# Output projection of a fused attention and experts kernel: products of 512 columns in place of 256, with four weight steps held on chip

**Profile.** The page is one execution under the profiler, slowest core; times in us unless marked ns, Lnnn a source line. Parts: engine busy times, 40 slices in busy tenths (PEclk is TensorE's granted clock), DMA queues, the critical chain, the costliest instruction groups (busy, mean ns, idle before and its releaser), DMA issues.

```text
span 2538.2 us, 39295 instructions
## 1 busy us (share of the span) xinstructions
PE 2493.7 (98%) x13649; PEld 2214.3 (87%) x13649; DVE 1629.1 (64%) x1689; ACT 1320.7 (52%) x1499; POOL 674.5 (27%) x523
## 2 busy tenths in 40 slices
PE   7999999999999999999999999999999999999997
PEld 6888978898889988899888998889988889988896
DVE  7776897666666665666566666656666566656654
ACT  5566323554446644556445565445654456544554
POOL 3221122223322232322223222322223222323211
PEclk9999999999999999999999999999999999999999
DMA  8785854897668966779766797765986669866686
GB/s 278 260 301 193 240 189 162 257 306 228 191 224 254 312 215 217 228 234 295 239 228 204 227 316 249 224 217 197 311 277 191 224 217 284 276 217 228 207 268 162
DMA packets 151790, 605.74 MB, mean 239 GB/s; under 512 B 20592, under 2 KB 37040, under 8 KB 151216
## 3 DMA queue, kind: packets, MB, share of 16 engines
q1 hardware_dynamic: 116304, 518.91, 57.1%
q0 software_dynamic: 35424, 86.00, 16.5%
HBM read 520.89 MB, written 100.70 MB: 245 GB/s over the span
## 4 chain that ended last, share of the span: by engine, by line
PE 93%; DVE 3%; DMA 2%; ACT 1%; issue 1%; POOL 0%; SPq 0%; ACTq 0%; DVEq 0%; POOLq 0%
PE psA L1543 18%; PE psA L1545 18%; PE psA L1544 18%; PE psH L1543 7%; PE psH L1545 7%; PE psH L1544 7%; PE psY L1543 4%; PE psY L1545 4%; PE psY L1544 3%; PE psX L1650 2%; PE psY L1575 2%; PE psX L1670 1%; DMA ew_raw<-ew_dram 1%; DMA xn_turned<-xraw 1%; PE psH L1689 1%
## 5 line engine op out<-in xcount | busy, mean ns | idle before, releaser
L1156 DVE TENSOR_TENSOR ew_lo<-ew_raw,ew_hi 128x1536 fp32r<-128x1536 f32 x384 | 693.9, 1816 | 340.1 <-ACT ew_hi L752 326.0
L752 ACT ACTIVATE ew_hi<-ew_raw 128x1536 fp32r<-128x1536 f32 x384 | 568.4, 1484 | 163.0 <-DMA ew_raw<-ew_dram 128.5
L1543 PE MATMUL psA<-xT_hi,pw_hi 128*128 128x512 f32 (+1 forms) x1544 | 621.3, 402 | 3.5 <-DVE xT_lo L1073 2.9
L746 ACT ACTIVATE pw_hi<-pw_raw 128x1024 fp32r<-128x1024 f32 x254 | 266.4, 1060 | 674.2 <-PE psA L1545 671.7
L1545 PE MATMUL psA<-xT_hi,pw_lo 128*128 128x512 f32 (+1 forms) x1544 | 610.5, 395 | 0.0
L1544 PE MATMUL psA<-xT_lo,pw_hi 128*128 128x512 f32 (+1 forms) x1544 | 606.8, 393 | 0.0
L1151 DVE TENSOR_TENSOR pw_lo<-pw_raw,pw_hi 128x1024 fp32r<-128x1024 f32 x256 | 313.8, 1236 | 161.5 <-ACT pw_hi L746 156.1
L1543 PE MATMUL psH<-ew_hi,gT_hi 128*128 128x384 f32 x1024 | 352.7, 344 | 0.8
L1545 PEld LDWEIGHTS psA<-xT_hi,pw_lo 128*128 128x128 f32 x1544 | 292.4, 189 | 69.8
L1544 PEld LDWEIGHTS psA<-xT_lo,pw_hi 128*128 128x128 f32 x1544 | 294.9, 191 | 63.5
L1543 PEld LDWEIGHTS psA<-xT_hi,pw_hi 128*128 128x128 f32 x1544 | 291.5, 189 | 64.9 <-issue 4.7
(11 more groups left out here) (161 smaller groups left out, 3342.3 us busy)
## 6 DMA issues: line engine op xcount, KB each, us to landing
ew_raw<-ew_dram SPq DMA_DIRECT2D x384, 768.0 KB, 6.3
pw_raw<-proj_w_dram SPq DMA_DIRECT2D x256, 512.0 KB, 5.2
xn_scratch<-xt SPq DMA_DIRECT2D x33, 512.0 KB, 4.6
xt<-x_dram SPq DMA_DIRECT2D x32, 512.0 KB, 6.0
out_dram<-x_dram SPq DMA_DIRECT2D x32, 512.0 KB, 5.7
out_dram<-ot POOLq DMA_DIRECT2D x32, 512.0 KB, 12.4
xn<-xn_turned SPq DMA_DIRECT2D x29, 512.0 KB, 4.1
xn_turned<-xraw SPq DMA_DIRECT2D x28, 512.0 KB, 5.1
```

Source lines behind the costliest of these rows:

```text
L746: act.activation(dst[:, slot, :, :], pw_raw[:, slot, :, :], ACT.Copy).then_inc(s_pwhi, 1)
L752: act.activation(ew_hi[:, c % 3, :], ew_raw[:, c % 3, :], ACT.Copy).then_inc(s_ewhi, 1)
L1156: dve.tensor_tensor(ew_lo[:, c % 3, :], ew_raw[:, c % 3, :], ew_hi[:, c % 3, :].bitcast(F32), ALU.subtract).then_inc(s_ewlo, 1)
L1543: pe.matmul(dst, l_hi, r_hi_, start=first, stop=False)
```

**Old kernel.**

- median of 3 runs: 2541.22 us (2540.82 to 2541.46)
- the profiled execution's own time: 2539.86 us
- its span: 2538.2 us
- TensorE (PE) busy: 2493.7 us, 98%
- VectorE (DVE) busy: 1629.1 us, 64%
- ScalarE (ACT) busy: 1320.7 us, 52%
- GpSimd (POOL) busy: 674.5 us, 27%
- mean granted TensorE clock: 0.992
- HBM traffic: 245 GB/s over the span

**Task.**

```python
def attn(x):                                   # x is the layer-normed input, (4, 1024, 1024)
    q = (x @ Wq).reshape(B, S, H, Dh)
    v = (x @ Wv).reshape(B, S, H, Dh)
    states = scan(lambda prev, vt: lam * prev + vt, v)     # along the tokens of a sequence
    y = layernorm(q * states) * ln_g + ln_b
    return (y * silu(x @ Wg)) @ Wo             # Wo is 1024 x 1024
def experts(x):                                # 64 experts, top 8 of each token, 128 slots each
    ...
    h = silu(xg @ w1.T) * (xg @ v1.T)          # F = 384
    y = h @ w2
    return scatter_add(y * weight)
out = x + attn(xn) + experts(xn)               # all in float32
```

**Patch.** Wo is cut on the host into steps of 256 rows by 512 columns, where it was 1024 rows by 128 columns. Four steps make one half of the output's columns; they stay on chip in two pairs of buffers (pw2 and pw), and a pass (`out_pass`) sweeps them for two tiles of 128 tokens. Passes 0 and 1 take the first half, passes 2 and 3 the second. The buffers are laid out anew, the loops over mm of the output projection are written out, and the output copies and the accumulating transfers take tiles of 512 columns.

```diff
+        pw2_hi = place("pw2_hi", [P, 2, KC, P], F32R)
+        pw2_lo = place("pw2_lo", [P, 2, KC, P], F32R)
+        rt_hi, rt_lo = pw2_hi, pw2_lo
...
-        ot = place("ot", [P, 2 * NT, 2 * P], F32)
+        ot = place("ot", [P, 4, TB], F32)
...
+        def bank_out(j, i):
+
+            return psH if isinstance(j, int) and (j == 0 and i % 2 == 1 or j == 1 and i == 0) else psA
...
-            def out_copy(j, mm, w):
-                act.wait_ge(s_pj, n2(j, mm, w) + 1)
-                if w == 0:
-                    wait_alone(act, s_acc, 16 * (4 * j + mm + 1))
-                for t in (2 * w, 2 * w + 1):
-                    o = act.activation(ot[:, bass.ds((mm % 2) * NT + t, 1), :].rearrange("p a c -> p (a c)"), psA[:, w, (t % 2) * 2 * P:(t % 2 + 1) * 2 * P], ACT.Copy,
-                                       scale=col[:, 4, t:t + 1])
-                o.then_inc(s_go, 1)
+            def out_copy(j, i):
+                act.wait_ge(s_pj, n2(j, i, 1) + 1)
+                wait_alone(act, s_acc, 16 * (4 * j + i + 1))
+                for t in range(2):
+                    s = i % 2 * 2 + t
+                    act.activation(ot[:, s, :], bank_out(j, i)[:, t, :], ACT.Copy,
+                                   scale=col[:, 4, s:s + 1]).then_inc(s_go, 1)
...
-            def run_out(j, e, mm, splits, last):
+            def run_out(j, e, i, last):        # ScalarE
                 hT_hi_of(e)
                 if not last:
-                    take_xT(j, mm)
+                    take_xT(j, i)
                 piece_hi(e + 1, 0)
-                out_copy(j, mm, 0)
                 y_out(e, 0)
                 piece_hi(e + 1, 1)
                 y_out(e, 1)
                 gT_hi_of(e + 1)
                 piece_hi(e + 1, 2)
-                if splits:
-                    proj_hi(None, 0, half2(j, mm + 1), n2(j, mm, 1) + 1)
-                    proj_hi(None, 1, half2(j, mm + 1), n2(j, mm, 1) + 1)
+                if i == 1:
+                    for w in range(2):
+                        proj_hi(None, w, half2(j, 2), n2(j, 1, 0) + 1, pw2_hi)
                 piece_hi(e + 1, 3)
-                out_copy(j, mm, 1)
-                hidden_part(e + 1, c0=4)
+                out_copy(j, i)
+                if i == 1:
+                    piece_hi(e + 1, 4)
+                    for w in range(2):
+                        proj_hi(None, w, half2(j, 3), n2(j, 1, 1) + 1)
+                    hidden_part(e + 1, c0=5)
+                else:
+                    if i == 3 and not last:
+                        for w in range(2):
+                            proj_hi(None, w, half2(j, 4), n2(j, 3, 1) + 1)
+                    hidden_part(e + 1, c0=4)
...
+            def out_pass(j, i, pieces):        # TensorE, was out_proj
+                for q in pieces:
+                    if q == 0:
+                        pe.wait_ge(s_go, 16 * j + 8 + 2 * i + 2)
+                    if i == 0:
+                        pe.wait_ge(s_zlo, (KC - 1) * j + min(2 * q + 2, KC - 1))
+                        if q == 3:
+                            pe.wait_ge(s_zlo7, j + 1)
+                    if i % 2 == 0:
+                        pe.wait_ge(s_pwlo, NPJ * j + 3 * KC + 2 * i + q + 1)
...
+                    for kk in range(2):
+                        k = 2 * q + kk
+                        cols = slice(kk * TB, (kk + 1) * TB)
+                        for t in range(2):
+                            toks = slice((i % 2 * 2 + t) * P, (i % 2 * 2 + t + 1) * P)
+                            o = three(bank_out(j, i)[:, t, :], z_hi[:, k, toks], z_lo[:, k, toks],
+                                      hi[:, cols], lo[:, cols], k == 0, k == KC - 1)
+                    if q % 2 == 1:
+                        o.then_inc(s_pj, 1)
...
-            def run_out(j, e, mm, last):
-                out_proj(j, mm, 0)
+            def run_out(j, e, i, last):        # TensorE
+                out_pass(j, i, range(2))
                 hidden_turn(e)
-                out_proj(j, mm, 1, (0,))
+                out_pass(j, i, (2,))
                 output_mm(e)
                 gather_turn(e + 1)
-                out_proj(j, mm, 1, (1,))
+                out_pass(j, i, (3,))
                 hidden_mm(e + 1)
...
-    steps = np.concatenate([vq, cut(L0_attn_Wg).reshape(K, P, K * P), cut(L0_attn_Wo).reshape(K, P, K * P)])
+    wo = np.asarray(L0_attn_Wo).reshape(K // 2, 2, P, 2, D // 2).transpose(3, 0, 2, 1, 4).reshape(K, P, K * P)
+    steps = np.concatenate([vq, cut(L0_attn_Wg).reshape(K, P, K * P), wo])
```

More of the change, by code:

```diff
@@ L308, in each_vq, with each_out @@
                 body(mm)
[L310 to L319, removed]
+        def each_out(last, body):
+            for i in range(KC // 2):
+                body(i, not last or i < KC // 2 - 1)
         def tiles_under(p):
@@ L406, in load_rest, with load_first @@
                     load_piece(e, 3 + c, PIECES * e + 1 + c)
-            def load_first(e):
-                for c in range(3):
+            def load_first(e, cs=range(3)):
+                for c in cs:
                     load_piece(e, c, PIECES * e - 2 + c)
@@ L457, in _ @@
                     store_w(NB - 1)
+                if mm < 2:
+                    for w in range(2):
+                        load_proj(0, 3 * KC + 2 * mm + w + 4)
+                    if mm == 1:
+                        for w in range(2):
+                            load_proj(0, NPJ + w)
                 next_xn(0, mm)
-                for w in range(2):
-                    load_proj(0, 3 * KC + 2 * mm + w + 4)
+                if mm == 2:
+                    for w in range(2):
+                        load_proj(0, NPJ + 2 + w)
                 for i in range(2):
@@ L481, in _ @@
                         load_piece(0, c)
+                    for w in range(2):
+                        load_proj(1, 3 * KC + w + 4)
                 next_xn(1, mm)
[L483 to L489, removed]
+                if mm == 1:
+                    for w in range(2):
+                        load_proj(1, 3 * KC + w + 6)
+                load_rest(mm)
+                if mm == 3:
+                    for w in range(2):
+                        load_proj(1, NPJ + w + 2)
+                if mm == 1:
+                    load_first(2, range(2))
+                    for w in range(2):
+                        load_proj(1, NPJ + w)
+                    load_first(2, (2,))
                 else:
@@ L516, in run, with load_out, outp @@
                         load_rest(e0 + 6, (1, 2))
-                load_first(e0 + 7)
-                def outp(mm, loads, splits):
-                    if not last:
[L521 to L527, removed]
-                    if splits:
-                        load_first(e0 + 8 + mm)
-                each_out(sp, last, outp)
+                def load_out(i):
+                    sp.wait_ge(s_pwlo, NPJ * j + 3 * KC + i - 1)
+                    sp.dma_start(pw_raw[:, i % 2, :, :].rearrange("p k c -> p (k c)"),
+                                 proj_w[3 * KC + i, :, :]).then_inc(s_pw[i % 2], 16)
+                load_first(e0 + 7, (0,))
+                load_out(4)
+                load_out(5)
+                load_first(e0 + 7, (1, 2))
+                def outp(i, more):
+                    if not last:
+                        next_xn(j, i)
+                    load_rest(e0 + 7 + i)
+                    if i == 1:
+                        load_out(6)
+                        load_out(7)
+                        load_first(e0 + 9, range(2))
+                        if not last:
+                            load_out(8)
+                            load_out(9)
+                        load_first(e0 + 9, (2,))
+                    else:
+                        if i == 3 and not last:
+                            load_out(10)
+                            load_out(11)
+                        if more:
+                            load_first(e0 + 8 + i)
+                each_out(last, outp)
             phases(sp, run)
@@ L688, in run, with outp @@
                     z_lo_of(j, m)
-                def outp(mm, loads, splits):
+                def outp(mm, more):
                     scatter(e0 + 6 + mm, 4 * j + mm)
-                    if splits:
+                    if more:
                         gather_next(e0 + 7 + mm)
@@ L695, in outp @@
                     add_out(j, mm)
-                each_out(pool, last, outp)
+                each_out(last, outp)
             phases(pool, run)
@@ L851, in _ @@
                         act.wait_ge(s_xst[u], 16 * (NTILE // 8))
-                    ahead(0, 3 * KC, pw2_hi)
+                    ahead(0, 3 * KC, pw3_hi)
                 gate(0, m)
                 if m == KC - 2:
-                    ahead(0, 3 * KC + 1, pw2_hi)
+                    ahead(0, 3 * KC + 1, pw3_hi)
                 router_step(NTILE - KC + m)
@@ L878, in _ @@
             for mm in range(KC // 2):
[L879 to L883, removed]
+                if mm == 0:
```

(125 more changed lines are left out.)

82 lines of the change are left out of this document (28 added, 54 removed).

**Predicted.** The prediction took TensorE, busy for 98% of the span, to bound the kernel. It summed 2541 - 18 (products) - 3.5 (z_lo waits) + 5 (copies) + 7 (pass 1 stalls) to about 2531 us, 8 times in 10 between 2520 and 2544 us.

**Effect.** The kernel now needs 1.4% more time.

| | before | after |
|---|---|---|
| median | 2541.02 us (2535.84 to 2541.46, 4 runs) | 2576.44 us (2567.13 to 2576.81, 4 runs) |
| ratio after to before, 95% interval | | 1.0144, 1.0129 to 1.0159 |
| span of the profiled execution | 2538.2 us | 2575.1 us |
| TensorE busy | 2493.7 us, 98% | 2458.8 us, 95% |
| mean granted clock | 0.992 | 0.978 |

The account below looks back on a forecast made before the run.

Parts of the forecast that it names:

- TensorE bounds the kernel: Whole kernel: TensorE is busy for 98% of the span, so every nanosecond per product and every new wait counts.
- products of 512 columns save 18 us: Output projection: one product at 0.234 us replaces two at 0.123, saving about 0.012 us, times 1536 about 18 us.
- Copies were said to stay the same: Whole kernel: the number of copies, like bytes and weight conversions, stays the same; no time was put on it.
- waits for z_lo, 3.5 us, go: First block's projection: the 3.5 us of waits mostly go, as a pass asks for z one weight step at a time.
- the output copies in block 0 cost 5 us: Pass edges in block 0: TensorE waits for two copies after a pass, three waits of about 1.5 us, some 5 us.
- In the later blocks no copy was waited for: Pass edges after block 0: a whole expert product covers the output copies, so no cost was added.
- pass 1 stalls for about 1 us in each of seven blocks: Pass 1: two more conversions ahead of an expert's sixth piece and Silu stall about 1 us per block, 7 us in all.
- strongest way to the other side: Pass 1, every block: sixth piece and Silu 3 to 4 us late, clock drops, 28 us or more, about 2552 us.

**Why the prediction was wrong.**

The prediction was 2531 us, between 2520 and 2544 us, faster; the kernel takes 2576.44 us where it took 2541.02 us. The main cause is the order of work on ScalarE and VectorE: conversions of projection weights were put in front of an expert's last pieces and its Silu, and TensorE, which needs hh with no slack, waits 39 us for it in the output phases, where it did not wait for it before. With eight of these calls (two for each engine, at two places) and their transfers moved behind the Silu, and nothing of the products changed, the kernel takes 2524.41 us: some 50 us of the outcome is this order. It is not the whole loss: the change also moved the operands to better addresses, and the kernel before with only that takes 2493.97 us, some 80 us less than the changed kernel and still 30 us less than the one with its order put right. What the written-out loops cost, 29 us, is of that size.

- **That TensorE bounds the kernel, so that product time and waits count in full.** This held before. It stopped holding after: the chain of work that ended last runs through TensorE for 67% of the span, down from 93%, so a part of the shorter product time became waiting.
- **That products of 512 columns save 18 us.** The rate was right and its worth was not. At the layout of the change 512 columns take 0.2288 us and two of 256 take 2 x 0.1197 us, which makes 16 us for 1536 products. Made as 256 columns again, with the order put right, the kernel takes only 6 to 9 us more, and its waits for hh fall by 6.5 us. Copies were said to stay the same: ScalarE makes 64 fewer, of double width, which is in no wait of TensorE.
- **That waits for z_lo, 3.5 us, go, and that the output copies in block 0 cost 5 us, three waits of 1.5 us.** The waits for z_lo went. The waits for the copies are 7.5, 1.5 and 1.5 us: two came as forecast, and the first copy stands behind a transfer, an exponential and two conversions on ScalarE. From its first product to the first of block 1, the output phase of block 0 became 5 us longer, 61.3 us for 56.3 us. In the later blocks no copy was waited for, as forecast.
- **That pass 1 stalls for about 1 us in each of seven blocks, 7 us in all.** This is the step that failed. The place, the cause and the lack of slack were named rightly; the size was not. In six of the seven blocks the wait after pass 1 was 3.4 to 4.5 us, 23 us together, since ScalarE first stood 5.5 us before a raw weight step (read in block 4); in block 1 there was none. Each such wait was followed by products at 1.2 GHz, 0.43 us apart for 0.23 us, about 2 us more. With the conversions of pass 1 alone behind the Silu the kernel takes 2544.47 us, 32 us less. The prediction's strongest way to the other side, to which it did not give its number, had priced almost this case: 3 to 4 us late in every block, with the clock's drop 28 us or more.
- **What was left out: the gate phase.** The third and fourth weight steps are now converted before the first pass, also in front of pieces and the Silu. TensorE waits 1.9 to 2.6 us in pass 0 of each block from the third on. Moving these conversions too gave another 20 us.
- **What was left out: the written-out loops.** The diff writes out the four passes, and the loop over blocks gets a longer body. At its four returns TensorE now stands for 3.3 to 4.1 us, waiting for nothing that the profile shows, while packets of instructions move; a stretch at the lower clock follows. In the kernel before, the same loops written out and nothing else cost 29 us.
- **What was left out, on the other side: the layout.** The `ones` tile went from 128 columns to 2, and all large tiles moved from 24 bytes past a multiple of 32 to a multiple of 32. In the changed kernel, moving them back by 24 bytes costs 28 us; in the kernel before, moving them to a multiple of 32 brings 43 to 48 us. Without this piece of luck the change would have been 2.6% slower: the changed kernel at the old offset takes 2604.32 us.

The terms overlap, as a wait can hide behind another, and are not meant to add up: from 2541 us, 28 us less by the layout, 29 us more by the loops, 52 us more by the order, 5 us more in block 0 and at least 6 us less by the products make 2593 us, or 2578 us with the layout's 43 us, for a measured 2576 us.

**What to carry to other kernels.**

Where an engine in order works for two streams, the stream with no slack must come first: a conversion whose transfer lands 9 us after its request, put in front of a Silu that the bottleneck waits for, is what cost some 50 us here, three times the 16 us that the shorter products were worth. In a diff, cost also what it does besides its purpose: a loop written out lengthens the body of the loop around it, whose every return can then leave the engine idle (29 us here), and a small tile that shrinks moves every tile behind it, so judge a change against the kernel before at the same addresses. In a kernel bound by TensorE, try large float32 operands at a multiple of 32 bytes before tuning: that was worth 1.7 to 1.8% here, about three times what the change was made for.

**What the runs showed of the hardware.**

- The start of the operands in a partition changes the rate of products of the rounded float32 type (fp32r). At 24 bytes past a multiple of 32, 512, 384 and 256 columns take 0.2334, 0.1778 and 0.1227 us; at a multiple of 32, 0.2276, 0.1739 and 0.1197 us. Moving all tiles by 8 bytes was enough. All the better starts were 32 past a multiple of 64, the worse ones 24 or 56 past it. Offsets other than 24 and 0 within 32 bytes were not tried, nor were multiples of 64, and neither was which of the two operands, the stationary or the moving one, it takes.
- The Trainium skill (TensorE: Matmul & The Clock Gate, Back-to-back issue gap) gives N/2.4 + 2.5 ns for a single product at the higher clock, 216 ns for 512 columns, and about 131 ns for 512 columns in a stream of pairs of weight load and product. The trace differs from both: the kernel's pairs of weight load and product stand 228 ns apart at the better offset and 233 ns at the worse one, and the measurement decides.
- Returning to the start of the loop over blocks cost no visible gap with the inner loops kept and 3.3 to 4.1 us with them written out, and the queue of instructions moved 39 packets in the first case and 82 and 92 in the two others. With 0.64 MB in 39 packets one packet is 16 KB. Before, none of them moved between 800 and 2190 us, a time that holds all four returns; in the changed kernel 46 did, at the first return at 882.1, 888.0, 893.9 and 900.2 us, around the gap that ended at 891.41. Whose instructions they hold is not in the trace.
- The Trainium skill (Advanced Engine Details and Errata, ISA Cache) states 128 KB for TensorE and 256 instructions to 16 KB. By its figures, as an estimate, the written-out body of the changed kernel, some 1040 products with as many weight loads, takes about 130 KB, and the body before, with some 710, about 90 KB. The packets of the trace agree in size. With a body longer by another 192 products (the output projection made as 256 columns again) the waits put down to "issue" were 16.4 us for 15.4 us. That the body's length and nothing else decides was not shown: lengths between 710 and 1040 products were not tried, and the loops of the other engines were written out together with TensorE's.
- A wait of TensorE of 2.3 us (pass 0, ended at 1455.38) was followed by products 0.43 us apart for some 3 us, as much as one of 3.8 us (pass 1, ended at 1510.38), so that the short one cost nearly twice its length; the granted clock was 0.66 in the 5 us behind each. This is not so every time: of the six waits of 1.9 to 2.6 us in pass 0 four were followed by such a stretch, and two (ended at 2123.93 and 2451.59) by none, with a granted clock of 1.00. All ten waits of 3.3 to 4.5 us after pass 1 and at the returns of the loop were.
